# A four-layer graph network: the setup reordered, its last codes made inside the first layer, the edge attributes loaded there too

## The chip, the cores and the metric

One core of one Trainium2 chip (trn2) runs the whole program, in one launch. The metric is the device time in microseconds (us). It is the median of several executions.

## The reference

There are 3125 nodes with 16 numbers each and 103,125 edges, sorted by their destination. Four layers follow one another, each with `x = layernorm(x + layer(x))`:

```python
# layer 0: edge weights
out = segment_sum(x[src] * edge_weight[:, None] * weight, dst) + x * self_loop_weight
layer0 = clip(x + out, 0, 1)
# layer 1: mean over the sources
layer1 = (segment_sum(x[src], dst) / max(count, 1)) @ W_l.T + b_l + x @ W_r.T
# layer 2: a 16x16 matrix for each of 8 edge types, then a GRU cell
m = segment_sum(einsum('emh,eh->em', edge_emb[edge_type_8], x[src]), dst)
layer2 = gru(m, x)
# layer 3: a 16x16 matrix for each of 90 relations, times a score of the edge
score = concat([x[src] @ Ws.T, edge_attr_16 @ Ws.T, x[dst] @ Ws.T]) @ Wa.T
layer3 = segment_sum(einsum('ei,eio->eo', x[src], W_rel[edge_type_90]) * score, dst)
```

Only layer 3 needs the edges' attributes (103,125 x 16 numbers, 6.6 MB), and of each edge it needs one number, the attribute's part of the score.

## The kernel before, in words

**Tiles and batches.** 128 edges are a tile, an edge to a partition; there are 806 tiles, in 62 batches of 13. An array of one number for each edge is [128, 806].

**A batch of layer 0.** The source rows of four of the 13 tiles are gathered from the table in memory by GpSimd (`gather`, L584), those of the other nine are picked on TensorE: VectorE compares the batch's source codes with five rows of block numbers, which makes five blocks of one-hots (`look_up`, L1023), and TensorE multiplies these with the node table, held as three bf16 parts (`pick`, L1441, 9 x 5 x 3 = 135 matmuls). VectorE masks the result with `in_group` (L1044), sums it (L1052), multiplies by the edge weight (L1060) and splits the message into three bf16 parts (L1067, L1090, with ScalarE's L682 and L686). TensorE sums a batch's messages over the slots of its destinations (L1469) with a band matrix that ScalarE fills from `onehot8` (L683), and adds these sums to a window of `spread` (L1409 and VectorE's `add_window`, L960). `spread` [128, 3240] holds the sums of a layer; it must be zero before the first window is added. TensorE is two batches ahead: `pick(b + 2)` stands ahead of the sums of batch `b`, and the one-hots of batch `b + 2` are made in VectorE's `body(b)`, in the gaps between the other steps (`between`).

**The one-hots are kept.** Layers 2 and 3 use the same one-hots. So SyncE's queue stores those of each batch (`keep_lookup`, L461) and then loads the codes of batch `b + 2` (`send`, L446). `look_up(b + 2)` waits for both: for the codes, and for the store of batch `b`, whose buffer it overwrites. All of this, the loads of the setup and the table of layer 3 go through SyncE's one queue, in the order in which they are written down.

**Layer 1** counts instead of picking: VectorE's `make_onehots` (L968) compares `count_twice` with `codes1`, TensorE multiplies (L1564), ScalarE empties the banks into `tall` (L722). **Layers 2 and 3** pick again, from the kept one-hots.

**The setup** (L401 to L444, L557 to L568, L757 to L804, L837 to L942, L1616 to L1650). SyncE loads `dst`, `first`, `src`, 13 small pieces of `slot_first`, the two types, the weights, `x` and stacks 0 to 43 of the attributes (a stack is 8 tiles; there are 101). VectorE turns the numbers into what the layers need. In order: checks of the destinations (`bounds`, which decide `is_far`, a slow path for other graphs), the source codes `src_code`, which TensorE transposes (`codes`, L1627) and SyncE stores to memory; the five masks `in_group` (L900); the score's vectors; `onehot8` (L908, L909), `slot_code`; `codes1` for layer 1 (L922, L923), `type8`, `typed_slot`, `rows3`; `type90`, which TensorE transposes too; the gate biases. Only then comes `edges_ready`, which lets SyncE send the first codes and VectorE begin layer 0. These arrays of integers lie in `room`, the region of the one-hots, and so must be done with by then.

**The attributes' scores** are made on TensorE (`score_piece`, L1614), one 128x8 fp32 product for each stack, which the trace counts as two matmuls, in four pieces: stacks 0 to 19 and 20 to 43 in the setup, 44 to 73 between layers 0 and 1, 74 to 100 between layers 1 and 2. ScalarE copies them out (`take_scores`, L789). SyncE loads stacks 44 to 100 (L512) right after the first two `send`s.

**Between layers** VectorE copies the sums out, normalises (`norm`, L1261 to L1270), splits the new `x` for TensorE and clears `spread` (L1122, in layer 1 L1149).

## Time and profile before

| | us |
|---|---|
| median of 3 executions | 1649.54 (1648.11 to 1651.2) |
| the profiled execution's own time | 1654.37 |
| its span, first to last instruction | 1652.5 |
| busy: TensorE, VectorE, GpSimd, ScalarE | 1492.0, 1294.4, 906.7, 472.4 |
| setup, to the first pick | 0 to 51.9 |
| layer 0, to its last sums | 51.9 to 427.9 |
| layer 1 | 441 to 641 |
| layer 2 | 662 to 1075 |
| table of layer 3, then layer 3 | 1096 to 1155, then to the end |

The span is what the profile's rows add up to; the execution's own time is 1.87 us longer, and it lies 4.8 us (0.3%) above the median. In the trace's rows a start and a duration are in us from the first instruction; L and a number name a line of the kernel, SPq is SyncE as an issuer of transfers, and what stands behind "idle" or in brackets is how long the engine had stood still and what it then got.

### The profile page before, as it was taken

The page shows a single profiled execution, that of the slowest core. Times are in us where ns is not written, and L with a number is a line of the kernel's source. Part 1 is how long each engine was busy: PE and PEld are TensorE (multiplying, and loading weights), DVE is VectorE, ACT ScalarE, POOL GpSimd, SP SyncE. Part 2 cuts the span into 40 slices and gives each one's busy share as a digit, 9 for nine tenths or more (in the row PEclk, how much of TensorE's full clock was granted, in tenths as well). Part 3 has the DMA queues.
Part 4 walks back from the last instruction along what each step waited for, and adds up shares of the span by engine and source line. Part 5 has one row for each costly group of instructions (what it writes and reads, how often), then busy time and mean ns, then how long its engine had stood idle before and what let it go on. Part 6 is the DMA issues. An engine that isn't in the chain of part 4 may idle for free.

```text
span 1652.5 us, 76759 instructions
## 1 busy us (share of the span) xinstructions
PE 1492.0 (90%) x32002; PEld 1320.4 (80%) x32002; DVE 1294.4 (78%) x2307; ACT 472.4 (29%) x1305; POOL 906.7 (55%) x910
## 2 busy tenths in 40 slices
PE   3899999999888887999999999857899999999995
PEld 3889989998755656899989999723788888888884
DVE  8689989998799996465655566455799999999997
ACT  0122222222388883133333333333111111111111
POOL 1466666776000000677777777400777777777772
PEclk9999999999699997899999999855999999999997
DMA  5889989998100005777777777349556556565651
GB/s 145 308 302 321 314 286 320 320 324 280 37 0 0 0 0 67 197 234 218 232 211 221 227 228 224 104 177 365 175 175 197 182 183 198 175 204 175 202 179 42
DMA packets 206505, 320.23 MB, mean 194 GB/s; under 512 B 44801, under 2 KB 186369, under 8 KB 198273
## 3 DMA queue, kind: packets, MB, share of 16 engines
q1 hardware_dynamic: 176086, 311.87, 56.5%
q0 software_dynamic: 28768, 7.61, 4.8%
q8 instruction: 29, 0.48, 0.1%
q10 hardware_dynamic: 1610, 0.18, 0.1%
q14 instruction: 12, 0.09, 0.0%
HBM read 207.46 MB, written 112.12 MB: 193 GB/s over the span
## 4 chain that ended last, share of the span: by engine, by line
PE 45%; DMA 19%; DVE 16%; issue 11%; POOL 5%; ACT 2%; SPq 1%; DVEq 1%; POOLq 0%; ACTq 0%
PE psum L1441 30%; DMA rows<-rows,row_ring 10%; DVE room L968 7%; POOL rows L584 5%; DMA wide_room<-edge_codes 4%; PE psum L1454 4%; PE psum L1409 2%; DMA rows<-attr 2%; PE psum L1474 1%; PE psum L1682 1%; PE psum L1469 1%; DMA room<-edge_codes 1%; DVE msg L1111 1%; DMA rows<-in_x,row_ring 1%; PE psum L1486 1%
## 5 line engine op out<-in xcount | busy, mean ns | idle before, releaser
L584 POOL DMA_INDIRECT rows<-rows,row_ring x651 | 653.2, 1003 | 557.1 <-issue 532.3
L1441 PE MATMUL psum<-xparts,room 128*128 128x80 bf16 x22785 | 870.4, 203 | 18.9 <-DVE masked L1044 5.6
L1441 PEld LDWEIGHTS psum<-xparts,room 128*128 128x128 bf16 x22785 | 839.9, 101 | 46.5 <-issue 41.2
L584 POOL DMA_INDIRECT rows<-in_x,row_ring x248 | 245.6, 990 | 163.2 <-issue 92.8
L1044 DVE TENSOR_TENSOR masked<-psum,in_group 128x720 f32<-128x720 f32 (+2 forms) x186 | 155.4, 835 | 127.6 <-PE psum L1441 117.7
L968 DVE TENSOR_TENSOR room<-catT,src_codes 128x1792 bf16<-128x1792 f16 x124 | 161.9, 1345 | 8.8 <-issue 8.0
L722 ACT CAST room<-psum 128x1000 bf16<-128x1000 f32 x186 | 157.8, 888 | 36.3 <-PE psum L1564 36.1
L1023 DVE TENSOR_SCALAR room<-room,block_code 128x1152 bf16<-128x1152 f16 x310 | 160.4, 521 | 7.1 <-DMA room<-edge_codes 6.2
L1454 PE MATMUL psum<-wrel_parts,wide_room 90*128 90x256 bf16 x1302 | 152.9, 273 | 0.0
L1454 PEld LDWEIGHTS psum<-wrel_parts,wide_room 90*128 90x128 bf16 x1302 | 122.3, 98 | 25.2 <-issue 11.7
L1564 PE MATMUL psum<-room 128*128 128x200 bf16 x806 | 105.5, 257 | 37.4 <-ACT room L722 25.9
L1105 DVE TENSOR_TENSOR band_room<-psum,source_x 128x1792 f32<-128x1792 f32 x62 | 124.4, 2006 | 1.7 <-PE psum L1454 1.6
L1111 DVE TENSOR_REDUCE msg<-band_room 128x112 f32<-128x1792 f32 x62 | 124.3, 2005 | 0.1
L1564 PEld LDWEIGHTS psum<-room 128*128 128x128 bf16 x806 | 62.2, 99 | 67.7 <-ACT room L722 64.9
L676 ACT COPY msg<-rows 128x96 f32<-128x96 f32 x62 | 16.9, 272 | 347.4 <-DMA rows<-rows,row_ring 347.4
L1409 PE MATMUL psum<-win,slots 104*48 104x128 f32 (+3 forms) x496 | 102.4, 289 | 11.1 <-DVE spread L960 9.7
L1052 DVE TENSOR_REDUCE rows<-masked 128x144 f32<-128x720 f32 x124 | 109.0, 879 | 2.2
L640 ACT CAST row_ring<-row_number 128x4 int32 (+5 forms) x186 | 35.9, 194 | 186.7 <-DMA rows<-rows,row_ring 128.2
L1081 DVE TENSOR_TENSOR rest<-rows,parts 128x208 f32<-128x208 f32 x62 | 23.3, 376 | 77.3 <-ACT parts L689 74.0
L960 DVE TENSOR_TENSOR spread<-spread,psum 49x128 f32 (+6 forms) x248 | 67.5, 272 | 17.9 <-PE psum L1409 17.7
L953 DVE TENSOR_SCALAR win<-count,slot_code 104x128 f32<-104x128 f16 x248 | 71.4, 288 | 0.0
L1075 DVE TENSOR_TENSOR wide_room<-count,typed_slot 128x832 bf16<-128x832 f16 x62 | 62.9, 1014 | 0.0
(190 smaller groups left out, 1328.8 us busy)
## 6 DMA issues: line engine op xcount, KB each, us to landing
pick_one_hots<-room SPq DMA_DIRECT2D x62, 1440.0 KB
room<-pick_one_hots SPq DMA_DIRECT2D x62, 1120.0 KB
room<-pick_one_hots SPq DMA_DIRECT2D x62, 800.0 KB
room<-pick_one_hots SPq DMA_DIRECT2D x31, 640.0 KB
rows<-attr SPq DMA_DIRECT2D x25, 765.0 KB, 8.2
room<-edge_codes SPq DMA_DIRECT2D x62, 288.0 KB
room<-pick_one_hots SPq DMA_DIRECT2D x31, 480.0 KB
wide_room<-edge_codes SPq DMA_DIRECT2D x62, 224.0 KB
```

What stands on the lines that cost most here:

```text
L584: nc.gpsimd.indirect_dma_start(rows[:, q, t, 0:width], None, table_of(layer), bass.IndirectOffsetOnAxis(row_ring[:, q, t:t + 1], 0)).then_ ...
L722: nc.scalar.copy(tall[:, q, 0:HI * SLOTS].rearrange("p (h t w) -> p t h w", h=HI, w=W)[:, lo:hi], gang_sums((q + k) % 2, hi - lo).rearrang ...
L968: last = V.tensor_tensor(edge_onehot[:, q, :, lo:hi, :], count_twice[:, 0:hi - lo, :].unsqueeze(1).to_broadcast(shape), code.unsqueeze(2). ...
L1023: last = V.tensor_scalar(lookup[:, q, k, 0:n * P], code_all[:, q, 0:n * P], block_code[:, k:k + 1], None, ALU.is_equal)
L1044: V.tensor_tensor(mask.rearrange("p (t d a) -> p t d a", t=n, a=GROUPS), picked_rows(layer, q).rearrange("p t (d a) -> p t d a", a=GROUPS) ...
L1052: V.tensor_reduce(row, mask.rearrange("p (t d a) -> p t d a", t=n, a=GROUPS), AX.X, ALU.add).then_inc(reduced[layer], 1)
L1105: V.tensor_tensor(prod.rearrange("p (t o i) -> p t o i", t=n, o=D), mats.rearrange("p (t o i) -> p t o i", t=n, o=D), source.unsqueeze(2). ...
L1111: V.tensor_reduce(msg[:, q, first:T, :], prod.rearrange("p (t o i) -> p t o i", t=n, o=D), AX.X, ALU.add)
L1409: nc.tensor.matmul(psum[0:c, WINDOW_BANK, 0:P], slots[:, q, 0:c], win[:, q, :], start=True, stop=True).then_inc(window_ready[layer], 1)
L1441: last = nc.tensor.matmul(picked_rows(layer, q)[:, t, :], one_hots[:, q, j, t * P:(t + 1) * P], xparts[:, j, k, :], start=j == 0 and k == ...
L1454: last = nc.tensor.matmul(matrices[:, t * D * D:(t + 1) * D * D], type_lookup[0:RELS, q, t * P:(t + 1) * P], type_parts[:, k, :], start=k ...
L1564: last = nc.tensor.matmul(gang_sums((q + k) % 2, hi - lo)[:, t - lo, :], edge_onehot[:, q, t // 2, 0:P, t % 2], edge_onehot[:, q, t // 2, ...
```

## The change

- VectorE clears the tail of the attributes first and reports `cleared` twice, so that SyncE can load the edge numbers earlier. SyncE loads `src` first, `slot_first` in one piece instead of 13, `type90` ahead of `type8`. The two loads for the score's vectors go first on ScalarE's queue.
- The setup's order on VectorE is: identity, source codes, score inputs, `count`, destination checks, `type90`, score vectors, `far`, `edges_ready`. GpSimd makes `diff` ahead of `count_i`.
- The masks `in_group` are made in layer 0, after the look-ups of batches 0 and 1. The slots (`onehot8`, `slot_code`) are made in `body(0)`, before its fourth look-up; ScalarE waits for them (`slots_known`) before it fills its first band. `codes1` and `typed_slot`, then `rows3` and the gate biases are made at the end of `body(1)`; then comes `edges_done`.
- The raw edge numbers lie in the attributes' place, past stack 13, one word a number. So only stacks 0 to 13 are loaded in the setup; SyncE loads stacks 14 to 100 after `edges_done`, behind the store of batch 3 and the codes of batch 5 and ahead of the store of batch 4.
- The pieces are stacks 0 to 13 in the setup, 14 to 43 between layers 0 and 1, 44 to 68 between layers 1 and 2, and 69 to 100 between TensorE's products of the gates and its transposes for layer 3's table.
- ScalarE clears `spread`: for layer 0 after `edges_done`, for the others right after the sums have been turned (`sums_ready`). VectorE's memsets L1122 and L1149 go; it waits for `spread_cleared` ahead of `body(3)` in picking layers and ahead of the batches in layer 1.
- TensorE makes the products `wrel` and `bounds` after the score vectors.

The diff, without renamings, the slow path's waits and the lines that move unchanged:

```diff
-PIECES = [(0, 20), (20, 44), (44, 74), (74, STACKS)]
-PIECE_BANK = [4, 4, 5, 4]
+PIECES = [(0, 14), (14, 44), (44, 69), (69, STACKS)]
+PIECE_BANK = [4, 5, 4, 4]
+EARLY = PIECES[0][1]
...
-WEIGHTS = 15
+WEIGHTS = 13
...
+        room = Room(attr[:].rearrange("p s e -> p (s e)")[:, EARLY * P:FULL_STACKS * P], (FULL_STACKS - EARLY) * P)
+        edge_i = {n: room.cut(TILES, i32) for n in ("dst", "src", "type8", "type90", "first", "start")}
+        window, type90 = (room.cut(TILES) for _ in range(2))
...
-        room = Room(region, ROOM)
-        edge_i = {n: room.cut(2 * TILES, i32) for n in ("dst", "src", "type8", "type90", "first", "start")}
-        window, type90 = (room.cut(2 * TILES, fp32) for _ in range(2))
...
-        order = ["bounds", "codes0_0", "codes0_1", "wrel", "score_w", "score_wide", "codes1_0", "codes1_1"]
+        order = ["codes0_0", "codes0_1", "score_w", "score_wide", "bounds", "wrel", "codes1_0", "codes1_1"]
...
+            load_edges(edge_i["src"], "src", loaded["src"])
             load_edges(edge_i["dst"], "dst", loaded["dst"])
             sp.dma_start(edge_i["first"], a["first"].partition_broadcast(P)).then_inc(loaded["first"], 16)
-            load_edges(edge_i["src"], "src", loaded["src"])
-            for t in range(T):
-                sp.dma_start(slot_first[t * W:(t + 1) * W, :], a["first_by_tile"][t, :].partition_broadcast(W)).then_inc(loaded["first"], 16)
+            sp.dma_start(slot_first[:], a["first_by_slot"]).then_inc(loaded["first"], 16)
...
-            sp.dma_start(attr[:, 0:early, :], a["attr_stacks"][:, 0:early, :]).then_inc(loaded["attr0"], 16)
+            sp.dma_start(attr[:, 0:EARLY, :], a["attr_stacks"][:, 0:EARLY, :]).then_inc(loaded["attr"], 16)
...
+            def load_late_attr():
+                save_codes(1)
+                sp.wait_ge(edges_done, 1)
+                top, last = (WHOLE - FULL_STACKS * STACK) * D, FULL_STACKS
+                sp.dma_start(attr[:, EARLY:last, :], a["attr_stacks"][:, EARLY:last, :]).then_inc(loaded["attr"], 16)
...
+            def send_all():
+                for q in range(2):
+                    send(q, q)
+                for b in range(4):
+                    keep_lookup(b, b % 2)
+                    send(b + 2, b % 2)
+                load_late_attr()
+                with sp.Fori(0, TURNS - 3) as i:
                     for q in range(2):
-                        keep_lookup(i * 2 + q, q)
-                        send(i * 2 + 2 + q, q)
+                        keep_lookup(i * 2 + (4 + q), q)
+                        send(i * 2 + (6 + q), q)
...
+            def clear_spread():
+                nc.scalar.copy(spread[:], zeros[:, 0:1].to_broadcast([P, SPREAD])).then_inc(spread_cleared, 1)
...
+                        if isinstance(b, int) and b == 0:
+                            act.wait_ge(slots_known, 1)
...
                 body(1, 1, 0, True, 1)
+                if layer == 0:
+                    act.wait_ge(edges_done, 1)
+                    clear_spread()
...
             feed(0)
+            act.wait_ge(sums_ready, 1)
+            clear_spread()
             root(1)
...
+                        if before == 0:
+                            slots_of_edges(near_link)
...
+                        if layer == 0 and before == 1:
+                            codes_of_edges(near_link)
+                            last_of_setup(near_link)
...
-                near_link(V.memset(spread[:], 0.0))
+                if layer == 0:
+                    for k in range(GROUPS - 1):
+                        V.tensor_scalar(in_group[:, :, k], src_a, float(k), None, ALU.is_equal)
...
                 for b in range(4):
+                    if b == 3:
+                        dve.wait_ge(spread_cleared, layer + 1)
                     body(b, b % 2, b // 2, True, b)
...
             linear(gate_w, 4 * D)
+            score_piece(3)
             pe.wait_ge(cat_ready, 5)
             transpose("t3")
             pe.wait_ge(catT_ready, 6)
+            pe.wait_ge(attr_scored, 4)
```

`slots_of_edges` holds the lines of L906 to L912, `codes_of_edges` those of L918 to L923 and L927, `last_of_setup` those of L928 and L932 to L934. The copy `type8` (L926) is made on the slow path only.

## Rows read from the trace of the kernel before

**Rows 1.** The page: its fourth part by engine, and one group of its fifth.
```profile
PE 45%; DMA 19%; DVE 16%; issue 11%; POOL 5%; ACT 2%; SPq 1%; DVEq 1%; POOLq 0%; ACTq 0%
...
L722 ACT CAST room<-psum 128x1000 bf16<-128x1000 f32 x186 | 157.8, 888 | 36.3 <-PE psum L1564 36.1
```

**Rows 2.** The chain of waits, 0 to 130 us: start, duration, what.
```profile
21.47 5.77 DVE in_group L900 x5
...
41.98 10.05 PE psum L1614 x48
...
67.59 7.04 PE psum L1441 x135
...
94.34 5.00 PE psum L1441 x135
```

**Rows 3.** The timeline, VectorE and GpSimd in the first 10 us.
```profile
2.79 3.72 DVE L850 CAST count<-masked 128x640 f16<-128x640 int32 x1
...
3.12 3.03 POOL L565 MEMSET band_room<- 128x3536 bf16 x1
...
9.22 0.99 DVE L862 TENSOR_REDUCE bounds<-room 128x1 f32<-128x806 f32 x1
```

**Rows 4.** The timeline, VectorE from 28 to 51 us.
```profile
28.13 0.23 DVE L906 TENSOR_SCALAR past_eights<-eights,block_code 104x12 f32<-104x12 int32 x1 [0.26 <-DVE score_wide L903]
...
32.70 0.28 DVE L912 SCALAR_TENSOR_TENSOR slot_code<-slot_first,slot_w,slot_start 104x62 f32<-104x62 int32 x1
33.62 0.58 DVE L880 TENSOR_SCALAR spread<-row_number 128x806 f32<-128x806 f32 x1 [0.63 <-DVE slot_code L912]
...
40.45 0.17 DVE L934 COPY gate_b<-b_hh 128x16 f32<-128x16 f32 x1
...
42.21 0.82 DVE L1005 CAST xparts<-cat 128x400 bf16<-128x400 f32 x1 [1.59 <-PE psum L1627]
...
46.19 4.38 DVE L1023 TENSOR_SCALAR room<-room,block_code 128x1152 bf16<-128x1152 f16 x10 [0.35 <-DVE xparts L1008]
```

**Rows 5.** The timeline, the start of layer 0, 43 to 68 us.
```profile
43.03 1.10 SPq L512 DMA_DIRECT2D attr<-in_attr_stacks  x1
...
51.88 9.88 PE L1441 MATMUL psum<-xparts,room 128*128 128x80 bf16 x232
...
58.40 0.91 DVE L1044 TENSOR_TENSOR masked<-psum,in_group 128x720 f32<-128x720 f32 x1 [4.44 <-PE psum L1441]
...
62.63 0.52 DVE L1023 TENSOR_SCALAR room<-room,block_code 128x1152 bf16<-128x1152 f16 x1 [3.33 <-DMA room<-edge_codes]
...
65.45 0.38 DVE L1060 TENSOR_TENSOR msg<-rows,edge_w 128x208 f32<-128x208 f32 x1 [1.05 <-DMA rows<-in_x,row_ring]
...
67.75 0.89 DVE L1044 TENSOR_TENSOR masked<-psum,in_group 128x720 f32<-128x720 f32 x1
```

**Rows 6.** The page's sixth part: transfers, KB of each.
```profile
pick_one_hots<-room SPq DMA_DIRECT2D x62, 1440.0 KB
...
attr<-in_attr_stacks SPq DMA_DIRECT2D x1, 3584.0 KB
```

**Rows 7.** One stretch: length, busy of each engine, granted clock, DMA share, GB/s.
```profile
70.00:72.00 2.00, 2.00 (x34) 2.00 (x32) 2.00 (x6) 1.00 (x3) 1.39 (x3) 0.50 1.02 357
```

**Rows 8.** The timeline, from layer 0 to layer 1.
```profile
427.83 12.97 PE L1614 MATMUL psum<-attr_w,attr 128*128 128x8 f32 x60
...
440.00 2.76 DVE L1149 MEMSET spread<- 128x3240 f32 x1 [0.62 <-issue]
440.83 0.36 ACT L789 COPY attr_score<-psum 128x240 f32<-128x240 f32 x1 [4.90 <-PE psum L1614]
```

**Rows 9.** The chain of waits, from layer 1 to layer 2.
```profile
655.12 10.55 DMA rows<-cat
```

**Rows 10.** The timeline, from layer 2 to the first masks of layer 3.
```profile
1094.23 1.75 PE L1368 MATMUL psum<-ident,cat 128*128 128x128 f32 x7 [12.38 <-DVEq L1272]
...
1155.32 0.74 DVE L1044 TENSOR_TENSOR masked<-psum,in_group 128x560 f32<-128x560 f32 x1 [2.02 <-PE psum L1441]
```

More of the change, by code:

```diff
@@ L268, in gnn_kernel @@
         edges_ready = sem("edges_ready")
+        slots_known = sem("slots_known")
+        edges_done = sem("edges_done")
+        spread_cleared = sem("spread_cleared")
         scores_w_ready = sem("scores_w_ready")
@@ L273, in gnn_kernel @@
         codesT_part = sem("codesT_part")
-        codes_saved = [sem(f"codes_saved{k}") for k in range(2)]
+        codes_saved = sem("codes_saved")
         filled = sem("filled")
@@ L508, in _ @@
             with sp.If_eq(is_far, 0):
-                send(0, 0)
-                send(1, 1)
-            top, last = (WHOLE - FULL_STACKS * STACK) * D, FULL_STACKS
-            sp.dma_start(attr[:, early:last, :], a["attr_stacks"][:, early:last, :]).then_inc(loaded["attr1"], 16)
-            sp.dma_start(attr[0:top, last, :], a["attr_top"]).then_inc(loaded["attr1"], 16)
-            sp.dma_start(attr[top:top + D, last, 0:LAST], a["attr_tail"]).then_inc(loaded["attr1"], 16)
-            save_codes(1)
-            with sp.If_eq(is_far, 0):
-                send_rest()
+                send_all()
+            with sp.Else():
+                load_late_attr()
             sp.wait_ge(wrel_out, 1)
@@ L783, in _, with take_scores @@
             codes_out(1)
-            def take_scores(first, last):
-                lo, hi = PIECES[first][0] * STACK, min(PIECES[last][1] * STACK, TILES)
-                act.wait_ge(attr_filled, last + 1)
-                nc.scalar.copy(attr_score[:, lo:hi], psum[:, PIECE_BANK[last], 0:hi - lo]).then_inc(attr_scored, 1)
-            take_scores(0, 1)
+            def take_scores(k):
+                lo, hi = PIECES[k][0] * STACK, min(PIECES[k][1] * STACK, TILES)
+                act.wait_ge(attr_filled, k + 1)
+                nc.scalar.copy(attr_score[:, lo:hi], psum[:, PIECE_BANK[k], 0:hi - lo]).then_inc(attr_scored, 1)
+            take_scores(0)
             act.wait_ge(far_ready, 1)
@@ L841, in _ @@
             V.memset(edge_w[64:P, WHOLE:TILES], 0.0)
-            V.memset(attr[64:P, FULL_STACKS, :], 0.0)
+            link(V.memset(attr[64:P, FULL_STACKS, :], 0.0))
+            dve.sem_inc(cleared, 1)
             V.memset(cat[:], 0.0)
@@ L848, in _ @@
             V.memset(eps[:], EPS)
-            dve.wait_ge(iota_done, 2)
-            V.tensor_copy(count[:], count_i)
+            dve.wait_ge(iota_done, 1)
             for j in range(BLOCKS):
@@ L1381, in far_layer @@
                 c = FAR_COLS[layer]
+                if layer == 2:
+                    pe.wait_ge(cat_ready, 3)
                 for b in range(FAR_BANKS[layer]):
@@ L1617, in _ @@
             pe.wait_ge(const_done, 1)
-            pe.wait_ge(bounds_ready, 1)
-            nc.tensor.matmul(start("bounds")[0:1, 0:1], bounds[:, 0:1], ones[:], start=True, stop=True).then_inc(filled, 1)
             def codes(k, numbers):
@@ L1631, in _ @@
             codes(0, src_code)
-            b = start("wrel")
-            pe.wait_ge(loaded["weights"], 16 * WEIGHTS)
-            nc.tensor.matmul(b[0:RELS, 0:D * D], compT, setup_weights[:, 0:D * D],
-                             start=True, stop=True).then_inc(filled, 1)
             b = start("score_w")
@@ L1643, in _ @@
             last.then_inc(filled, 1)
+            b = start("bounds")
+            pe.wait_ge(bounds_ready, 1)
+            nc.tensor.matmul(b[0:1, 0:1], bounds[:, 0:1], ones[:], start=True, stop=True).then_inc(filled, 1)
+            b = start("wrel")
+            pe.wait_ge(loaded["weights"], 16 * WEIGHTS)
+            nc.tensor.matmul(b[0:RELS, 0:D * D], compT, setup_weights[:, 0:D * D],
+                             start=True, stop=True).then_inc(filled, 1)
             pe.wait_ge(scores_w_ready, 1)
-            pe.wait_ge(loaded["attr0"], 16)
+            pe.wait_ge(loaded["attr"], 16)
             score_piece(0)
```

164 lines of the change are left out of this document (86 added, 78 removed).

## The prediction

> **What bounds the kernel now.** I read the page's chain first: TensorE has 45% of it, transfers 19%, VectorE 16% [rows 1]. That is a mean over stages, so I followed the chain through the places that the diff touches. In the setup it runs through VectorE: five masks take 5.77 us, 48 score matmuls then 10.05 us on TensorE ahead of the first pick, and the third pick starts at 67.59 us [rows 2]. From the seventh pick (94.34) on, TensorE sets the pace, 5.00 us a pick [rows 2]. At the start of layer 0 the reader should see two stalls that no arithmetic explains: VectorE stands 3.33 us for the codes of batch 2, and 1.05 us for gathered rows [rows 5]. Both sit behind the late attributes, 3584 KB issued at 43.03 [rows 5, 6]. The change makes this start earlier, but the transfer larger and later.
>
> The sums are made against the profiled execution, 1654.37 us; the median of the runs shown is 4.8 us lower, and I take the difference off at the end. A measurement of this kernel tells about 0.2% (3.3 us) from no change.
>
> **Setup.** A wide one-operand step takes 0.58 us [rows 4], a wide two-operand step or reduction 0.99 [rows 3]. Between the constants and `edges_ready` there remain six of the first kind (3.4), seven of the second (7.0), and 18 small ones at about 0.23, as L906 [rows 4] (4.1): 14.5 us. Masks, slots, codes and biases are gone from there. When does it start? The `count` cast of 640 numbers took 3.72 us and ended at 6.51; GpSimd's memset ran from 3.12 to 6.15 [rows 3]. A cast of 806 numbers of the same kind would take some 0.6 undisturbed, so the cast was held by the memset. In the new order `count` comes later and is short, but the constants and the source cast fall beside the same memset; I let them begin at 6.2. So `edges_ready` is at 6.2 + 14.5 + 0.3 for the register = 21.0. The loads it needs are issued before 11 us; I hide them.
>
> The Trainium skill ("SBUF — State Buffer", section "Who interferes with whom") says that VectorE's two-port casts and GpSimd's instructions lock each other out for a whole instruction; the trace agrees with its 3.72 us. It speaks against starting the source cast early. Were there no such lock, the numbers would be done up to 1 us earlier, and the sum 1 us better.
>
> TensorE has the score vectors at 20.3 and `wrel` until 20.9; 28 score matmuls at 0.216 (12.97 for 60 [rows 8]) end at 27.0, seven transposes at 1.75 [rows 10] end at 28.8: the first pick begins there, 23.1 us earlier than before (51.88 [rows 5]).
>
> **Batches 0 and 1.** VectorE: parts of `x` 42.21 to 46.19 = 4.0, ten look-ups 4.38 [rows 4], five masks 5.77 [rows 2]: 21.1 to 35.3. TensorE's first pick takes 58.40 - 51.88 = 6.5 [rows 5] and also ends at 35.3, so the masks cost nothing; with a faster pick they would. `body(0)`: 67.75 - 58.40 less the two stalls = 4.97 [rows 5]; I add 1.0 for rows still landing; the slots are 28.13 to 32.98 = 4.85 [rows 4] and stand ahead of the fourth look-up, so TensorE waits for them in full. It ends at 46.2, the third pick starts at 46.1 (67.59 before: 21.5 earlier). ScalarE's band for batch 0 waits for the slots, but is needed only after this pick. `body(1)` 5.0: 51.2. Then codes, relation numbers and biases: 33.62 to 40.62 = 7.0 less two casts of 0.58 = 5.8 [rows 4]. `edges_done` is at 57.1. VectorE is then some 4 us behind TensorE, but the next stall swallows this.
>
> **The late attributes.** They go in at 57.2, ahead of the store of batch 4 and the codes of batch 6. The size: 86 stacks of 64 KB = 5504 KB, tails 45, store 1440, codes 288: 7277 KB. Before, 3584 and 45 of attributes, 202 of saved codes, and two stores with their codes, 3456, were in the same queue: 7287 KB [rows 6], from 43.03 until the rows behind them landed at 65.45 [rows 5], 22.4 us. So I expect look-up 6 at 79.6. Bounds: the 357 GB/s of the saturated stretch [rows 7] gives 20.9 us; 300 GB/s gives 24.8. From that first look-up to the pick it is 67.59 - 62.63 - 1.05 = 3.9 [rows 2, 5] and 0.4 for the two window steps that batch 0 lacks: the seventh pick starts at 84.0. Before: 94.34 [rows 2]. **Gain 10.3.** Hence of 21.5 us half is given back: TensorE stands still from about 75 to 84. After the old stall of some 3 us the granted clock was 0.50, the 1.2 GHz level, in the third pick [rows 7], which took 7.04 us where a pick later takes 5.00 [rows 2]. The new stall comes in mid-layer and costs this once more: **+2.0** (bounds 0 and 4, one pick more at the low level). Start: -8.3.
>
> **Clearing on ScalarE.** 3240 columns; a copy of 800 to 1000 columns takes 0.888 [rows 1], so about 3.0 us (bounds 2.8 and 3.6). From layer 0 to 1 it lies beside VectorE's normalising. VectorE's memset of 2.76 at 440.00 goes, but TensorE is busy with the same 60 score matmuls (30 stacks either way) and is let into layer 1 by ScalarE's copy, 440.83 + 0.36 = 441.2 [rows 8]. So at most 442.76 - 441.2 = 1.6 is won, at least nothing; I take **-1.5**. From layer 1 to 2 the chain goes through the table's store, 10.55 us [rows 9], and neither the memset nor four matmuls fewer are on it: 0. In layer 3 VectorE still waited 2.02 us after its memset [rows 10]: 0.
>
> **The fourth piece.** 32 stacks, 64 matmuls at 0.216 = 13.8 us, go where TensorE stood idle for 12.38 us before the transposes at 1094.23 [rows 10]: 1.4 us too long. ScalarE's clearing lies ahead of its copies there and adds about 0.3. The table and its stores follow at once: **+1.7** (bounds 0 and 3).
>
> Sum: -8.3 - 1.5 + 1.7 = -8.1, from 1654.37 to 1646.3, and from the median 1649.54 to **1641.4**.
>
> **Rivals.**
> (A) The transfer costs more: at 300 GB/s it takes 2.4 us more, and two picks run at 1.2 GHz (+2), and the memset's removal brings nothing (+1.5). Then it is -2.2: 1647.3, no change. For it: rows that gather while the queue is full landed late before. Against: 357 GB/s was held. 0.18.
> (B) The setup is not ready at 21 us, since `x` in its small rows and the early stacks come last in SyncE's queue: 3 to 5 us late, -4: 1645.5. Before, nobody waited for them, since so much lay ahead. 0.10.
> (C) Slower: layer 0 does not recover. The stores and codes of a batch are 1728 KB, 1.77 MB; a batch takes (427.9 - 94.3)/56 = 5.96 us, so 297 GB/s are needed of 357 [rows 7]. If after the long load the stores stay a turn late, so that each look-up waits for its codes, a batch takes perhaps 0.3 us longer: 56 x 0.3 = 17, less 8: 1658. It decides if the queue yields under 297 GB/s. Against: it recovered from 3584 KB by the seventh pick. 0.12.
> (D) The codes and stores slip past the attributes on the 16 engines: up to 10 us of stall vanish, 1631. Against it speaks the 3.33 us wait of before [rows 5]. 0.06.
>
> **Numbers.** The forecast has 0.54; with its bounds it reaches from 1636 to 1647. Faster by over 0.2% (below 1646.2): 0.50 of it, all of D, 0.06 of B, 0.03 of A: 0.65. Slower (above 1652.8): C and 0.02 of A, 0.14. Between: 0.21. The range leaves out C and most of D: 1634 to 1651.5.
>
> **What would show it.** The first pick near 29 us; the third near 46; the attributes issued near 57; TensorE idle for 8 to 10 us just before a pick near 84, with VectorE's look-up waiting for codes; a half clock behind it; layer 1's first `make_onehots` right after the score copy, 1.5 us sooner against the end of layer 0; transposes for layer 3's table right behind score matmuls. I am wrong if the seventh pick starts after 90 us, if layer 0 from there to its end is more than 3 us longer than before, or if the time between layers 2 and 3 grows by more than 3 us.

## The result, and the profile after

| | before | changed |
|---|---|---|
| median, in runs beside each other | 1650.84 us (1648.11 to 1651.29, 11 runs) | 1645.3 us (1642.15 to 1651.53, 11 runs) |
| ratio changed / before | | 0.9972, 95% interval 0.9959 to 0.9985 |
| profiled execution: own time, span | 1654.37, 1652.5 | 1645.04, 1643.2 |

The changed kernel is faster by 0.28%, about 4.6 us, with an interval from 2.5 to 6.8 us. The forecast was 8.1 us less. The two profiled executions differ by 9.3 us in span and the medians by 5.5, so the span as a whole is a poor witness here; the account is made place by place.

The chain of waits of the changed kernel, from the setup to the eighth pick (start, duration, what):

```profile
3.31 2.93 DVE ident L879
...
20.51 6.07 PE psum L1655 x28
...
38.46 2.69 DMA rows<-in_x,row_ring
...
42.19 4.71 DVE onehot L944 x8
...
65.52 18.17 DMA room<-edge_codes
...
88.70 5.76 PE psum L1484 x135
...
95.24 4.84 PE psum L1484 x135
```

The masks and the 48 score matmuls of [rows 2] are gone from it. In their place stand 28 score matmuls, 2.69 us for gathered rows, the slots, and one transfer of 18.17 us: the codes of batch 6 behind the late attributes.

The timeline of the changed kernel where layer 0 starts; these lines answer to [rows 4, 5]:

```profile
21.27 0.82 SPq L447 DMA_DIRECT2D room<-edge_codes  x2
...
27.54 0.34 SPq L462 DMA_DIRECT2D pick_one_hots<-room  x1
...
27.96 6.59 PE L1484 MATMUL psum<-xparts,room 128*128 128x80 bf16 x164
...
29.58 4.72 DVE L1157 TENSOR_SCALAR in_group<-spread 128x806 bf16<-128x806 f32 x4
29.68 0.34 SPq L462 DMA_DIRECT2D pick_one_hots<-room  x1
...
31.45 4.09 POOL L593 DMA_INDIRECT rows<-in_x,row_ring  x1 [25.30 <-ACT row_ring L652]
34.02 1.40 DVE L1158 TENSOR_SCALAR in_group<-spread 128x806 bf16<-128x806 f32 x1
35.45 0.91 DVE L1072 TENSOR_TENSOR masked<-psum,in_group 128x720 f32<-128x720 f32 x1
...
41.17 0.37 DVE L1088 TENSOR_TENSOR msg<-rows,edge_w 128x208 f32<-128x208 f32 x1 [3.15 <-DMA rows<-in_x,row_ring]
...
47.66 0.28 DVE L948 SCALAR_TENSOR_TENSOR slot_code<-slot_first,slot_w,slot_start 104x62 f32<-104x62 int32 x1
...
49.38 6.68 PE L1484 MATMUL psum<-xparts,room 128*128 128x80 bf16 x135 [9.27 <-DVE room L1051]
...
60.04 0.34 SPq L476 DMA_DIRECT2D attr<-in_attr_stacks  x1
60.05 2.89 ACT L638 CAST spread<-zeros 128x3240 f32<-128x3240 bf16 x1 [3.42 <-DVEq L967]
...
83.71 0.52 DVE L1051 TENSOR_SCALAR room<-room,block_code 128x1152 bf16<-128x1152 f16 x1 [10.25 <-DMA room<-edge_codes]
...
88.53 5.94 PE L1484 MATMUL psum<-xparts,room 128*128 128x80 bf16 x135
...
95.08 5.00 PE L1484 MATMUL psum<-xparts,room 128*128 128x80 bf16 x135
```

Three things are to be seen. The setup is as forecast: codes asked for at 21.27, first pick at 27.96, no idle time on VectorE ahead of the first mask step at 35.45. Then VectorE stands 3.15 us for gathered rows, and after that it makes the slots, 42.11 to 47.94; the two together keep TensorE waiting (9.27 us). And the look-up of batch 6, whose codes are queued behind the attributes of 60.04, begins only at 83.71, after VectorE has stood 10.25 us.

The DMA view of the changed kernel from 60 to 84 us, its first line and one of its issues (KB each, median us to landing), in place of the 3584 KB of [rows 6]:

```profile
DMA packets 1922, 9.25 MB, mean 386 GB/s; under 512 B 1115, under 2 KB 1368, under 8 KB 1547
...
attr<-in_attr_stacks SPq DMA_DIRECT2D x1, 5504.0 KB, 17.0
```

The stretches at this stall, with the columns of [rows 7]:

```profile
82.00:84.00 2.00, 0.00 (x0) 0.00 (x0) 0.29 (x1) 0.00 (x0) 0.00 (x0) 0.50 1.02 419
...
88.00:90.00 2.00, 2.00 (x37) 2.00 (x37) 2.00 (x4) 0.40 (x2) 1.69 (x2) 0.50 0.72 279
...
92.00:94.00 2.00, 2.00 (x61) 2.00 (x58) 1.08 (x4) 0.14 (x1) 1.70 (x2) 1.00 0.71 230
```

TensorE had nothing to do from 82 to 84; the granted clock was 0.50 (1.2 GHz) there and still in the first 2 us of the seventh pick, then it rose. The pick took 5.94 instead of 5.00.

The timeline from layer 0 to 1 [rows 8], and from layer 2 to layer 3's table [rows 10]:

```profile
423.85 12.97 PE L1655 MATMUL psum<-attr_w,attr 128*128 128x8 f32 x60
423.95 2.89 ACT L638 CAST spread<-zeros 128x3240 f32<-128x3240 bf16 x1 [4.15 <-PE psum L1461]
...
435.57 2.62 DVE L996 TENSOR_TENSOR room<-catT,src_codes 128x1792 bf16<-128x1792 f16 x2 [0.18 <-DVE xparts L1186]
436.85 0.36 ACT L809 COPY attr_score<-psum 128x240 f32<-128x240 f32 x1 [4.91 <-PE psum L1655]
437.26 1.68 PE L1607 MATMUL psum<-room 128*128 128x200 bf16 x9 [0.45 <-ACT attr_score L809]
...
1074.21 13.82 PE L1655 MATMUL psum<-attr_w,attr 128*128 128x8 f32 x64
1087.89 1.73 PE L1409 MATMUL psum<-ident,cat 128*128 128x128 f32 x7
```

The memset stood between VectorE's split of `x` and its first `make_onehots`; now this comes before the scores' end, and ScalarE's clearing (2.89 us) is long done. At layer 3's table the transposes follow the scores without idle time, where TensorE had waited 12.38 us.

### The profile page after: what moved, and what is told of

Read it like the earlier page. It is cut to its first block, busy times and chain, and to the rows that moved or that the text cites. A ratio compares the mean times of both kernels' runs of the same rounds, so it can differ in the third digit from the quotient of the medians.

```text
span 1643.2 us, 76728 instructions
## 1 busy us (share of the span) xinstructions
PE 1494.6 (91%) x32002; PEld 1322.8 (81%) x32002; DVE 1279.4 (78%) x2302; ACT 486.5 (30%) x1310; POOL 910.4 (55%) x910
## 4 chain that ended last, share of the span: by engine, by line
PE 57%; DVE 16%; DMA 14%; issue 8%; POOL 2%; ACT 1%; DVEq 1%; SPq 1%; POOLq 0%; ACTq 0%
PE psum L1484 38%; DVE room L996 7%; DMA rows<-rows,row_ring 6%; PE psum L1497 5%; DMA wide_room<-edge_codes 3%; PE psum L1452 2%; DMA rows<-attr 2%; PE psum L1655 2%; POOL rows L593 2%; PE psum L1517 2%; DVE masked L1072 2%; PE psum L1529 2%; PE psum L1512 1%; DVE msg L1144 1%; PE psum L1723 1%
## 5 line engine op out<-in xcount | busy, mean ns | idle before, releaser
L1051 DVE TENSOR_SCALAR room<-room,block_code 128x1152 bf16<-128x1152 f16 x310 | 160.1, 520 | 10.6 <-DMA room<-edge_codes 10.2
L1497 PEld LDWEIGHTS psum<-wrel_parts,wide_room 90*128 90x128 bf16 x1302 | 122.1, 98 | 25.4 <-issue 11.7
L688 ACT COPY msg<-rows 128x96 f32<-128x96 f32 x62 | 16.9, 272 | 349.6 <-DMA rows<-rows,row_ring 349.6
L1452 PEld LDWEIGHTS psum<-win,slots 104*48 104x48 f32 (+3 forms) x496 | 36.5, 113 | 33.9 <-issue 25.6
```

Of the source, the lines that this page charges most:

```text
L1051: last = V.tensor_scalar(lookup[:, q, k, 0:n * P], code_all[:, q, 0:n * P], block_code[:, k:k + 1], None, ALU.is_equal)
L1452: nc.tensor.matmul(psum[0:c, WINDOW_BANK, 0:P], slots[:, q, 0:c], win[:, q, :], start=True, stop=True).then_inc(window_ready[layer], 1)
L1497: last = nc.tensor.matmul(matrices[:, t * D * D:(t + 1) * D * D], type_lookup[0:RELS, q, t * P:(t + 1) * P], type_parts[:, k, :], start=k ...
```

## The experiments

The fifteen runs came in four groups (1 to 4, 5 to 8, 9 to 12, 13 to 15), each with the kernel before beside it; ratios are to that one. Its median was 1652.26, 1650.29, 1651.11 and 1655.05 us in the four, so between groups the ratios are to be compared and not the medians. The table has the marks of the profiles that the verdicts rest on, each mark from one execution: when VectorE masks batch b of layer 0, when the layer's last sums are turned, and the time.

| kernel | b=10 | b=55 | b=61 | turned | median | ratio |
|---|---|---|---|---|---|---|
| before | 122.0 | 380.2 | 417.2 | 427.9 | 1650.84 | 1 |
| changed | 117.1 | 374.5 | 413.6 | 423.9 | 1645.3 | 0.9972 |
| 1 masks split | 115.7 | 373.1 | 412.7 | 422.9 | 1646.57 | 0.9959 |
| 2 load spread | 105.5 | 365.8 | 403.9 | 414.2 | 1639.16 | 0.9913 |
| 5 changed again | 118.5 | 374.4 | 411.1 | 421.8 | 1646.91 | 0.9977 |
| 6 early ring | 116.9 | 374.5 | 412.4 | 423.1 | 1644.95 | 0.9965 |
| 7 load at the end | 105.0 | 362.1 | 402.9 | 419.2 | 1642.05 | 0.9949 |
| 8 = 7, 6 and 3 | 104.4 | 361.8 | 401.4 | 419.0 | 1639.84 | 0.9939 |
| 9 ring and masks | 112.1 | 369.4 | 408.5 | 418.8 | 1640.28 | 0.9940 |
| 10 part spread | 105.2 | 362.7 | 399.1 | 415.9 | 1638.08 | 0.9920 |
| 11 = 10 and 9 | 108.8 | 366.0 | 403.7 | 420.4 | 1641.19 | 0.9938 |
| 12 = 2, 9 and 3 | 108.8 | 369.0 | 406.8 | 417.6 | 1637.45 | 0.9917 |
| 13 load after rows | 105.8 | 364.0 | 400.4 | 411.1 | 1634.67 | 0.9880 |
| 14 = 13 and ring | 104.3 | 360.8 | 397.2 | 407.9 | 1634.28 | 0.9874 |
| 15 = 10 again | 105.2 | 363.1 | 401.7 | 418.4 | 1639.6 | 0.9908 |

**1. Only the masks of batches 0 and 1 ahead of batch 0**, the rest after `edges_done`.

```diff
-                    for k in range(GROUPS - 1):
-                        V.tensor_scalar(in_group[:, :, k], src_a, float(k), None, ALU.is_equal)
+                    near_link(masks_of(0, 2 * T))
...
                             last_of_setup(near_link)
+                            near_link(masks_of(2 * T, TILES))
```

> The changed kernel, but only the masks of batches 0 and 1 (26 of 806 columns) are made ahead of body(0); the other 780 columns follow edges_done in body(1), and ScalarE's clearing waits for them. Theory 1 (the masks on VectorE held GpSimd's first gather, which took 4.09 us in the changed kernel): the first gather takes about 1.1 us, the message of batch 0 starts near 38.5 instead of 41.2, edges_done comes near 57 instead of 60, and the seventh pick starts near 85.5 instead of 88.5; the time is 2 to 3 us below the changed kernel's. Theory 2 (the first gather is slow by itself, for its first use or because stores fill the DMA engines): it still takes about 4 us, and the time moves by less than 1 us, or is up to 2 us longer because the later masks delay body(2).

Measured: 1646.57 us, ratio 0.9959 (0.9942 to 0.9976), not to be told from the changed kernel. The timeline, GpSimd and the first message:

```profile
31.43 1.14 POOL L594 DMA_INDIRECT rows<-in_x,row_ring  x1 [25.29 <-ACT row_ring L653]
...
35.37 0.94 POOL L594 DMA_INDIRECT rows<-in_x,row_ring  x1 [0.30 <-issue]
...
40.91 0.37 DVE L1094 TENSOR_TENSOR msg<-rows,edge_w 128x208 f32<-128x208 f32 x1 [3.50 <-DMA rows<-in_x,row_ring]
```

With short masks the first gather takes 1.14 us instead of 4.09: the masks did hold it. But the fourth gather, done at 36.31, has its rows only at 40.91, and the message is 0.3 us earlier. So the held gather is real, but freeing it alone brings the batch almost nothing.

**2. The late load in 43 pieces**, two stacks behind each batch's codes from batch 4 on.

```diff
+                for b in range(4, BATCHES - 2):
+                    keep_lookup(b, b % 2)
+                    send(b + 2, b % 2)
+                    if b - 4 in range(len(CHUNKS)):
+                        load_chunk(b - 4)
```

> The changed kernel, but stacks 14 to 99 of the attributes are loaded in 43 pieces of two stacks, one behind the codes of each batch from batch 4 on, instead of all in one. Theory A (one long transfer in the queue costs the start of layer 0 the time from about 73 to 88 us, and the queue has room for 128 KB more a batch: 1856 KB in 5.6 us is 338 GB/s): the seventh pick starts near 72 to 74, layer 0 ends 11 to 15 us earlier, and the time is 10 to 15 us below the changed kernel's, near 1633. Theory B (layer 0 is bound by transfers as soon as they grow): the start wins the same 15 us, but each of the 43 batches takes 0.3 us longer and gives 13 us back, so that the time is within 3 us of the changed kernel's.

Measured: 1639.16 us, ratio 0.9913 (0.9900 to 0.9927). The stall is gone: batch 10 stands 11.7 us earlier. But layer 0 ends only 9.7 us earlier; from batch 10 to batch 55 it takes 260.3 us, the changed kernel 257.3. The windows from 100 to 380 us, the changed kernel's first, then this one's:

```profile
100.00:380.00 280.00, 277.19 (x7355) 264.94 (x7352) 252.38 (x588) 68.64 (x245) 189.31 (x195) 0.99 0.91 315
```

```profile
100.00:380.00 280.00, 271.67 (x7201) 259.16 (x7199) 248.58 (x576) 67.24 (x240) 190.10 (x192) 0.99 0.95 327
```

The 16 engines were busy 0.91 of the time and now 0.95. Over that stretch the kernel with the load spread lost 3.0 us, after it had saved 11.7. VectorE's look-ups of layer 0 stood 16.9 us for codes, against 10.2, which were all in the one stall. Not all of the 3.0 us need be the load's: 1.5 of them fall between batches 25 and 30, where the profiles differ by up to 4 us among themselves (see the last section).

**3. The pieces cut at stack 76**, so that the last one has 25 full stacks.

```diff
-PIECES = [(0, 14), (14, 44), (44, 69), (69, STACKS)]
+PIECES = [(0, 14), (14, 44), (44, 76), (76, STACKS)]
```

> The changed kernel with one number moved: the third piece of the scores is stacks 44 to 75, the fourth 76 to 100, so that 50 matmuls instead of 64 stand ahead of the transposes for layer 3's table, and 64 instead of 50 ahead of layer 2's first pick. If the fourth piece sets the start of the transposes, they start 1.2 to 1.4 us sooner against the end of layer 2, and the time falls by about 1.2 us; layer 2's start loses nothing, since its gathers wait for the table's store. If layer 2's start is TensorE's, it loses 3 us, and the time rises by 1.5 to 2.

Measured: 1644.96 us, 0.9948 (0.9935 to 0.9960). In the timeline:

```profile
1072.95 10.83 PE L1655 MATMUL psum<-attr_w,attr 128*128 128x8 f32 x50
...
1085.41 1.76 PE L1409 MATMUL psum<-ident,cat 128*128 128x128 f32 x7 [1.63 <-DVEq L1313]
```

TensorE waits again, 1.63 us, and from the last sums of layer 2 to the table's first product it takes 22.08 us: 22.10 before, 23.27 in the changed kernel. The fourth piece costs 1.2 us.

**4. VectorE's memset back** for layers 1 to 3, ScalarE clears only for layer 0.

```diff
+                if layer > 0:
+                    near_link(V.memset(spread[:], 0.0))
```

> The changed kernel, but in layers 1 to 3 VectorE clears the sums again with its memset, where it did before the change; ScalarE clears them for layer 0 alone. Expected from the two traces: only layer 1 shows it; its first counts on VectorE begin behind the memset, and layer 1 takes 1.3 us longer (13.3 from the scores' start to layer 1's steady part grew by that before). The time rises by 1.0 to 1.6 us. If the clearing were on the path in layers 2 and 3 too, it would rise by up to 8.

Measured: 1648.75 us, 0.9976 (0.9965 to 0.9986). Layer 1, from its first count to its last turned sums, took 199.78 us; before 199.83, changed 198.56. In the timeline:

```profile
436.24 2.76 DVE L1183 MEMSET spread<- 128x3240 f32 x1 [0.62 <-issue]
437.08 0.36 ACT L809 COPY attr_score<-psum 128x240 f32<-128x240 f32 x1 [4.91 <-PE psum L1651]
439.15 2.62 DVE L990 TENSOR_TENSOR room<-catT,src_codes 128x1792 bf16<-128x1792 f16 x2 [0.15 <-DVE spread L1183]
```

The first `make_onehots` stands behind the memset, 3.6 us later than at 435.57. Of these, 1.2 reach the layer's end.

**5. The changed kernel again**, in the same group as 6 to 8.

> The changed kernel itself, unaltered, beside the next three on the same chip, and as a second profile of it. Expected: 4 to 6 us below the kernel before; the third pick at 49.4 us and edges_done at 60.0 again, since nothing there hangs on chance; the seventh pick between 87 and 89; layer 3 between 495 and 502 us long, as in the profiles so far.

Measured: 1646.91 us, 0.9977 (0.9965 to 0.9989). Third pick 49.40, seventh 88.48, as in the first profile; but the seventh took 7.38 us and the eighth began at 96.49, 1.4 later. What the clock costs there is not fixed: behind stalls of 9.5 to 10.5 us on VectorE the seventh pick took 6.31 us in experiment 3, 7.22 in 4 and 7.03 in 6, so a difference of 1 us at batch 10 between two single profiles proves nothing.

**6. An early ring**: ScalarE writes the rows' indices of batches 0 and 1 behind `codes_out(0)`.

```diff
             codes_out(0)
+            for q in range(2):
+                nc.scalar.copy(row_ring[:, q, 0:BY_DMA[0][q]], rows0[:, q * T:q * T + BY_DMA[0][q]]).then_inc(ring_ready[0], 1)
```

> The changed kernel, but ScalarE writes the row numbers of batches 0 and 1 into the ring right after it has saved the source codes (near 14 us), instead of near 30.4 us behind the second codes and the first scores. GpSimd can then gather as soon as layer 0 begins, near 26 us, ahead of the stores of batches 0 and 1. Theory 1 (the message of batch 0 at 41.2 us waits for rows that stand behind these stores, and not for GpSimd's first instruction as such): the rows have landed by 38, the message starts near 38.1, edges_done comes near 57, the seventh pick near 85.5, and the time is 2.5 to 3 us below the changed kernel's. Theory 2 (the long first instruction on GpSimd is the cost): the first gathers run beside VectorE's look-ups and masks, are held again, and the message still starts at 41 or later.

Measured: 1644.95 us, 0.9965 (0.9951 to 0.9980). The timeline shows why the message still began at 40.74:

```profile
26.02 1.21 POOL L593 DMA_INDIRECT rows<-in_x,row_ring  x1 [19.88 <-DVEq L1041]
27.53 1.38 POOL L593 DMA_INDIRECT rows<-in_x,row_ring  x1 [0.30 <-issue]
...
29.21 6.31 POOL L593 DMA_INDIRECT rows<-in_x,row_ring  x1 [0.31 <-issue]
29.57 4.71 DVE L1160 TENSOR_SCALAR in_group<-spread 128x806 bf16<-128x806 f32 x4
```

Two gathers got out, the third ran into the masks and was held for 6.31 us. The message was 0.4 us earlier than in the changed kernel, and the third pick 0.8 (48.59).

**7. The load at the end**: stacks 14 to 43 in front of the store of batch 60, the rest behind that of batch 61.

```diff
+                load_middle()
                 for q in range(2):
                     keep_lookup(BATCHES - 2 + q, q)
+                load_late_attr()
```

> The changed kernel, but the late attributes are loaded at the end of layer 0: stacks 14 to 43 behind the codes of batch 61, the rest behind the store of batch 61. There no look-up comes behind them in the queue. Theory A (the load costs the start of layer 0 all that it stalls there, and nothing else bounds layer 0 but TensorE): the seventh pick starts near 73, every batch keeps its 5.6 us, layer 0 ends 14 to 16 us earlier, layer 1 begins without a wait for its scores, and the time is 13 to 16 us below the changed kernel's, near 1631. Theory B (without the stall the loop of stores and codes has no slack, and its batches run longer anyway): the seventh pick starts near 73, but layer 0 ends only 8 to 11 us earlier, as where the load was spread.

Measured: 1642.05 us, 0.9949 (0.9935 to 0.9963). Batch 10 is 12.2 us earlier, batch 61 still 10.8, the layer's end 4.7. The timeline of the last two batches:

```profile
396.64 0.43 SPq L480 DMA_DIRECT2D attr<-in_attr_stacks  x1
...
398.35 0.38 DVE L1096 TENSOR_TENSOR msg<-rows,edge_w 128x208 f32<-128x208 f32 x1
...
410.39 0.38 DVE L1096 TENSOR_TENSOR msg<-rows,edge_w 128x208 f32<-128x208 f32 x1 [5.68 <-DMA rows<-in_x,row_ring]
```

The last message waits for rows that were gathered beside the load. The batches themselves ran no longer (257.1 us from batch 10 to 55, 257.3 in the changed kernel), against theory B. The time is 4.9 us below the changed kernel beside it, far from the 13 to 16 of theory A, which had no wait at the end.

**8. The seventh, sixth and third together.**

> The last two together, with the piece sizes of 44 to 75 and 76 to 100: each part acts at another place of the chain, so their gains should add: 13 to 16 of the load, 2.5 to 3 of the ring, 1.2 of the pieces, 17 to 20 us below the changed kernel, near 1627. If the start of layer 0 is then bound by VectorE's slots and codes, the ring gives nothing more, and it is 14 to 17.

Measured: 1639.84 us, 0.9939 (0.9922 to 0.9957). That is 7.1 us below the changed kernel beside it (1646.91), where 14 to 20 were expected: batch 10 is 12.8 us earlier, but the last message waits for rows as in the seventh, and the layer's end is 4.9 earlier.

**9. The early ring and the split masks.** The diffs are those of 6 and 1.

> Both suspected delays of batch 0's rows are taken away at once: its ring is written by ScalarE behind the codes (the sixth experiment) and only the masks of batches 0 and 1 are made before batch 0 (the first). Each alone left the batch's message at 40.9 and 40.7 us. Theory: two causes in parallel, the ring that comes late and the gather that the masks hold, each covering for the other. Then the gathers are issued one behind another from 26.0, the fourth is out by 31, the message follows the reduction at about 37.1 us, 3.8 earlier, the third pick stands at about 45.5 and the 8th near 90, and the time is 1643 (1640 to 1646). Rival: the rows land late whatever the gathers do, because the stores and loads of the one-hots and codes fill the queues in this stretch; then the message stays at 40 to 41 us and the 8th pick at 93 to 94.

Measured: 1640.28 us, 0.9940 (0.9920 to 0.9960). In the timeline all eight gathers of batches 0 and 1 are free, and the message is earlier:

```profile
30.78 0.94 POOL L594 DMA_INDIRECT rows<-in_x,row_ring  x1 [0.30 <-issue]
...
38.79 0.37 DVE L1097 TENSOR_TENSOR msg<-rows,edge_w 128x208 f32<-128x208 f32 x1 [1.77 <-DMA rows<-in_x,row_ring]
```

It lies between the two theories: 38.79, against 37.1 and 40 to 41. The fourth gather was done at 31.72 and its rows came 7.1 us later; in the first experiment it was done at 36.31 and they came 4.6 later. Gathered 4.6 us sooner, they landed 2.1 us sooner. The stores of the one-hots of batches 0 and 1 are issued at 27.54 and 29.68, 1440 KB each and with 288 KB of codes behind each: 3.54 MB, at the 357 GB/s of [rows 7] 9.9 us, until 37.4 by this estimate. So ring and masks delayed the rows side by side: taking one away brought 0.3 or 0.4 us, both together 2.4. That the stores hold the remaining 1.77 us is argued from the transfers (265 GB/s from 37 to 38 us, 114 in the next, then 15) and no run took them away. They do not explain everything: in experiments 1 and 6 the transfers had fallen to 19 and 12 GB/s after 39 us and the fourth gather was done at 36.31 and 36.89, and yet the message began only at 40.91 and 40.74. The third pick is 2.6 us earlier (46.79), batch 10 5.0 us. Of these, 0.9 is the clock: TensorE had less idle time before the seventh pick, the granted clock was 1.00 there, and the pick took 5.00 us.

**10. Stacks 14 to 43 in fifteen pieces, the rest behind the store of batch 61, pieces cut at 76.**

```diff
+                    if b - 4 in range(len(CHUNKS)):
+                        load_chunk(b - 4)
                 for q in range(2):
                     keep_lookup(BATCHES - 2 + q, q)
+                load_late_attr()
```

> Stacks 14 to 43 in fifteen loads of two stacks behind the codes of batches 4 to 18, the rest of the attributes only behind the store of batch 61, and the pieces of scores cut at 76. Theory: the load costs what is queued behind it, and the late part has nothing behind it once the last codes are out; in the seventh experiment it was the middle part, in front of the last two batches' codes and beside their gathers, that gave 8.4 us back. Then the start is as in the second experiment (8th pick near 83), the end loses at most 3 us, layer 0's sums are turned by 412 and the time is 1636 (1633 to 1640). Rival: the gathered rows of the last batches are held by the late part itself (5.5 MB, some 17 us of transfer) whether the middle part is in front or not; then the last batches stall for 5 to 8 us as before, layer 0 ends at 418 to 420, and the time is 1641.

Measured: 1638.08 us, 0.9920 (0.9899 to 0.9941). Batch 61 is 14.5 us earlier than in the changed kernel, the layer's end 8.0. The last message stood 6.17 us for its rows, as the rival has it; the layer's end, 415.9, lies between the theory's 412 and the rival's 418 to 420, and the time in the theory's range. The late part is 3584 KB, not the 5.5 MB that the expectation gives it.

**11. The tenth with early ring and split masks.**

> The tenth with the early ring and the split masks of the ninth. If batch 0's message comes 3.8 us earlier as the ninth's theory has it, and layer 0 is not bound by its transfers, this is 3 to 4 us below the tenth; if layer 0 is bound by its transfers, or the rows land late anyway, it is within 1.5 us of it.

Measured: 1641.19 us, 0.9938 (0.9919 to 0.9958), no gain. The third pick is 2.4 us earlier than the tenth's (46.63 and 49.07), but the masks of batches 2 to 61 then stand ahead of batch 2's messages: its mask step begins at 63.13 instead of 59.80, and batch 10 at 108.8 instead of 105.2. Where the load no longer makes a stall that swallows them, splitting the masks costs more than it gives. My expectation had not priced that.

**12. The second with pieces cut at 76, early ring and split masks.**

> The second experiment (43 loads of two stacks over the layer) with the pieces cut at 76, the early ring and the split masks. Pieces: 1.2 us less than the second's 1639.2. Ring and masks: up to 3.8 us less if the layer is not bound by its transfers, nothing if it is (the second had a DMA share of 0.99 in its first stretch). So 1634 to 1638; below the eleventh if what is loaded late always costs the last batches, above it if the spread load's share of the transfers is what bounds the layer.

Measured: 1637.45 us, 0.9917 (0.9899 to 0.9934); batch 10 3.3 us behind the second's for the same reason. Not to be told from 2 and 10.

**13. The tenth, with the late load held until batch 61's rows have landed.**

```diff
+                for q in range(2):
+                    sp.wait_ge(gathered[0][q], TURNS * 16 * BY_DMA[0][q])
                 load_late_attr()
```

> The tenth, and SyncE waits until batch 61's gathered rows have landed before it loads the rest of the attributes. Theory: in the tenth the last batch's message stood 6.17 us behind its rows, which were gathered while the late load of 5.5 MB was already queued (393 to 395 us); with nothing queued behind the rows they land by 401.5, layer 0's sums are turned at 409.5 to 410.5 instead of 415.9, and the time is 5 to 6 us below the tenth's run of the same call. Rival: the gathered rows of the last batch wait for something else (the stores of the kept one-hots), and the message stays within 1 us of 407; or the load, now 7 us later, holds back the saving and loading of the relation weights at layer 0's end (those stand behind it on SyncE), and layer 1 starts no earlier than 428.

**15. The tenth again**, on the chip of 13 and 14.

> The tenth kernel again, unchanged, on the chip of the two above: 1638 (1636 to 1640), so that the thirteenth is compared with it directly and not over two chips.

Measured: 13 took 1634.67 us, 0.9880 (0.9855 to 0.9906); 15 took 1639.6 us, 0.9908 (0.9886 to 0.9929). The chain of waits at the end of layer 0, first of 15, then of 13:

```profile
398.08 11.48 DMA rows<-in_x,row_ring
...
409.59 0.39 DVE msg L1100
```

```profile
400.40 0.92 DVE masked L1086
401.34 0.92 DVE rows L1094
...
402.35 0.39 DVE msg L1102
```

In 15 the chain goes 11.48 us through gathered rows; in 13, where the load is issued at 400.08, the message follows its reduction. The last sums are turned at 411.1 instead of 418.4 (415.9 in the tenth), and layer 1's first product stands 7.2 us earlier (424.49 for 431.73), so the load's later place costs nothing there. The median is 4.9 us lower. The late load held the rows; this is settled.

**14. The thirteenth and the early ring.**

> The thirteenth and the early ring of batches 0 and 1, with the masks whole. In the sixth experiment the ring alone took 0.8 us off the second batch; nothing else in layer 0 is stalled now, so 0.5 to 1 us less than the thirteenth, which lies inside the interval.

Measured: 1634.28 us, 0.9874 (0.9851 to 0.9897). That is the lowest median of all, 1.3% below the kernel before and by the ratios 1.0% below the changed one; against 13 it is no difference.

## Why the prediction was right or wrong

**The setup** was right: `edges_ready` near 21.3 (21.0), first pick 27.96 (28.8), masks hidden (35.42 for 35.3). Rival B is out. The cast that was held moved with GpSimd's memset: now the identity takes 3.00 us and ends at 6.23, and the source numbers begin at 6.38 (6.2).

**The step that failed** is "I add 1.0 for rows still landing". VectorE stood 3.15 us. I had taken the figure from [rows 5], the 1.05 us of the kernel before. But there VectorE had first stood 3.33 us for codes; the rows were landing meanwhile, and 1.05 was only what was left of their wait. The fourth gather was done at 58.85 and the message began at 65.45, 6.6 us later. The change takes the wait for codes away, and then nothing hides the wait for rows. In the changed kernel the ring is written at 30.28, the masks hold the first gather, the fourth is done at 39.40 and the message begins at 41.17; with both out of the way it begins at 38.79 (experiments 1, 6 and 9). The slots took 1.0 us more than 4.85 too: their eight compares 4.79 us instead of 4.00, and `past_eights` took 0.41 instead of 0.23. The compares took 4.79 to 4.83 in experiments 1, 6 and 9 as well; GpSimd's gathers ran beside them in each, but no run tests whether that is the reason. Together they make the third pick 3.3 us late (49.38 for 46.1) and `edges_done` 2.9 (60.0 for 57.1).

The Trainium skill ("SBUF — State Buffer", section "Who interferes with whom") says that a compare with one input can run in a mode that takes the port VectorE shares with GpSimd, and then locks GpSimd out for the whole instruction. The first gather agrees: 4.09 us beside the masks and 1.14 without most of them. I had used the rule for the cast and not looked for who runs beside the moved masks.

**The transfer** was nearly right in time: 23.7 us from issue to look-up 6 for 22.4. Its size was not: the DMA view of 60 to 84 us has 9.25 MB at a mean of 386 GB/s, while I had counted 7277 KB (7.45 MB) at about 330. What I left out is the store of batch 5 and the codes of batch 7, asked for at 69.93 and 70.49, 1.77 MB: they stand behind the codes of batch 6, but after 84 us only 0.43 MB was still to come before the next store, so most of them had been moved in the same stretch. More was moved, and faster, and the two errors cancelled. With 0.4 more from look-up to pick, the seventh pick began at 88.53 for 84.0: 2.9 + 1.2 + 0.4.

**The clock** cost 0.9 us (5.94 for 5.00) in this profile and 2.4 in the repeat, for +2.0 forecast. At the eighth pick the gain is 99.96 - 95.08 = 4.9 us, where 8.3 was forecast, and 3.5 in the repeat. From batch 10 to the turned sums layer 0 then took 306.8 us for 305.9.

**The clearing** brought 1.3 us in layer 1 (forecast 1.5), 1.2 by experiment 4. **The fourth piece** cost 1.2 (forecast 1.7), given back by experiment 3. So the sum reads -4.9 - 1.3 + 1.2 = -5.0, +0.9 for the rest of layer 0: -4.1, against -4.6 measured. The stages came in the order and by the waits that were forecast, but the start was mis-sized by 3.4 us, and in it the rows' wait was read from a place where another wait hid most of it.

**The rivals.** A is close to the time, 1647.3, but by another way: the transfer took 23.7 of its 24.8 us, and the rest came from the rows. C did not happen, since the queue caught up by the next batch; experiment 2 shows something like it on a small scale, look-ups that wait for codes and 1.5 to 3 us over 45 batches, when the load is spread over them. D is out: the codes waited 18.17 us. The point that would have made me wrong, a seventh pick after 90 us, was missed by 1.5 us.

**Where the rest of the expected gain went.** The first pick is 23.9 us earlier than before and the third 18.2, but the eighth 4.9. What lies between is the load in front of the next batches' codes: with it spread (experiment 2) batch 10 gains another 11.7 us. With its second part held until nothing needs the queue (13, 14), layer 0 ends another 3 us and more before the second experiment's.

The Trainium skill ("DMA: Bandwidth & Descriptors", section "Queues, rings and completion order") says that an engine takes turns between queues by packets, but that a transfer's semaphore is raised only after all earlier writes of that engine, across its queues. By its first half alone the gathered rows, on GpSimd's queue, would slip past a load on SyncE's; by its second half they count as landed only behind what each engine had written before. The traces do not show them slip past: in the tenth kernel the load was issued at 393.24 and landed 14.6 us later, at 407.8, and the message that waited for rows began at 407.11, 10.4 us after the last gather was done and 0.7 before the load had landed. In experiment 15 it was 0.9 before, in the seventh 0.7. That the wait lasts nearly as long as the load does not follow from either half, and no run shows what ties the two.

## What to carry to other kernels

A large load costs what is queued or gathered behind it nearly until it lands, on its own queue and, here, on GpSimd's; put it where nothing is due, and hold it with a wait until the last small transfer has landed. Before a step is moved, look for who runs beside it in the new place (here GpSimd's gathers), not only for what it no longer delays. If a trace shows a short wait behind a longer one, the short one is only what was left over: a change that removes the longer one can bring out the rest of it. If two causes stand side by side, taking one away proves nothing: take both away, then put them back one by one.

## What the runs showed of the hardware

- Layer 0's batches take 5.62 us each wherever nothing is stalled, in every kernel (28.1 for five), but from batch 25 to 30 the profiles of the table have 31 to 35 us. It is in the kernel before too (206.9 to 239.7). There too one message waits for gathered rows, 3.62 us in the changed kernel, 3.98 before, 4.67 in experiment 12 and 4.63 in 2, and behind it the granted clock of the changed kernel is 0.50 from 228 to 230 us. In experiment 14 the message waits 3.61 us, the clock stays at 1.00 behind it, and the stretch takes 31.0 us. GpSimd had paused 3.8 to 4.3 us before one of its gathers there in the first four, with no cause that the traces show. This line is the changed kernel's, from the timeline:

```profile
224.48 0.38 DVE L1088 TENSOR_TENSOR msg<-rows,edge_w 128x208 f32<-128x208 f32 x1 [3.62 <-DMA rows<-in_x,row_ring]
```

- Layer 3 took 497.5 us before and 496.0 in the changed kernel, and from 493.8 to 502.0 in the other profiles, though none of these kernels changes anything behind its first batches. So two spans can differ by 9.3 us where the medians differ by 5.5.
- The 16 engines were busy for 0.95 of 280 us at 327 GB/s in experiment 2, and TensorE still got 271.67 us of work in it.
